# A fused image-and-text attention block with experts: order of the first maxima, the output weights and the second choice of tokens

## Chip, cores and metric
One Trainium2 chip, one core. The metric is the device time of one execution in microseconds (us); less is better. Beside it stand profiled executions, each with the span of its instructions.

## What is computed
The image (4, 5, 128, 128) is cut into 256 patches of 8x8x5 for each of the 4 images, projected to 256 features, normalised and scaled by `gamma`. 512 text tokens are appended (768 tokens), and attention and an expert layer follow, each with a residual:

```python
h = concat([norm(patches @ W) * gamma, txt], axis=1)          # (4, 768, 256)
x = rmsnorm(layernorm(h), norm_w)
q, k, v = x @ Wq, x @ Wkv[:, :1024], x @ Wkv[:, 1024:]        # 16 heads of 64
attn = softmax(mask_causal(q @ k.T / 8))
h = h + (sigmoid(x @ Wg) * (attn @ v)) @ Wout
z = layernorm(h)
probs = softmax(z @ gate_w)                                   # 8 experts
top_p, top_idx = top_k(probs.T, 192)                          # 192 tokens for each image and expert
y = gelu(z[top_idx] @ w1[e]) @ w2[e] * top_p
h = h + scatter_add(y, top_idx)
```

## The kernel before
**Precision.** Operands are split into a high part, rounded to the format of the matmul, and a low part, the rest; three products (high-high, low-high, high-low) are summed in PSUM (`three_terms`). ScalarE makes the high part (`*_hi`), VectorE or GpSimd (POOL) the low part by a subtraction (`*_lo`, `cut_low`).

**Attention.** 32 pairs of heads, n = 0 to 31, eight for each image. Every pair runs `first_head(n)` and `second_head(n)`, in which the order of work on each engine is written out by hand. A head has six pieces of a maximum pass (`max_piece`: scores by rows, VectorE takes row maxima; `join_maxima`; `turn_maxima` transposes them, ScalarE's `max_row` copies them and SyncE moves the row into `query_max`), six pieces of scores (`score_piece`), two exponentials for each piece on ScalarE, a low part `p_lo` on POOL (`low_part`), and the weighing of the values (`weigh_values`). The maxima of a head run half a pair ahead of its scores. Projections for pair n+2 are made in pair n (`project`, four pieces: two of q, two of k), and SyncE spreads them by twelve DMAs into `query_both`, `key_both`, `query_max`, `key_max` (`spread`; for pair 0 `first_spread`). The key spreads of pair n+1 stand ahead of `max_row(n, 1)` in SyncE's queue. The values of an image are 18 pieces, six token tiles by three groups of heads; for the first image the six tiles of the first group (`VALUES_FIRST`) are made ahead of pair 0. Two banks `pj_b` take all projections in turn; their order is worked out in `pj_numbers`. `Wout` is cut in pair 1: ScalarE's high parts ahead of the exponentials, POOL's low parts behind its `p_lo` pieces, eight of each.

**Start.** Filler matmuls (`keep_busy`) stand ahead of the token projection. The text rows are normalised first (`first_rows`), then the tokens: moments, root, scaling, `gamma`, second norm, `x_ready`. All constants share `const_in`. After the projections of pair 0 come four value pieces and the first projection of pair 1, then the maximum pass of head 0.

**Choice of tokens.** It runs for two images at a time (pass g = 0, 1). The probabilities go through memory and come back as rows of an image half, 384 wide; 24 rounds of eight maxima, their indices and a replacement (`top_step`) give 192 sorted values of either half. Then the second halves' 16 rows are moved by DMA to the partitions of the first (`move_second`), five VectorE steps take the better of the two sorted lists read against each other, and the result goes to memory (`store_best`) and back, spread over partitions (`load_picks`). POOL turns the indices to integers and gathers rows by indirect DMA (`fetch_rows`).

**Experts.** 16 jobs (pass, expert). Job j: gathered rows are transposed (`turn_rows`), `first_layer(j)` makes eight chunks, ScalarE applies gelu twice (high part and full), `second_layer(j, t)` makes three tiles, ScalarE multiplies by the probability (`weigh_rows`), POOL adds into the output by indirect DMA (`scatter_rows`). The next job's first layer stands ahead of this job's second layer on TensorE. Weights come on SyncE's queue (`load_weights`) and are cut in four pieces of 512 columns, high by `cut_high`, low by POOL (first two) and VectorE. Jobs take turns on two homes for W1 and two for W2; the W2 home of even jobs lies where the output weights were, that of odd jobs where the values were.

## Time and profile before

| | us |
|---|---|
| median of three runs | 1137.53 |
| lowest and highest | 1131.24, 1146.47 |
| profiled execution | 1141.61 |
| its span | 1139.8 |
| TensorE busy | 1050.6 |
| VectorE, ScalarE, POOL busy | 820.1, 708.1, 651.2 |

The span is the time from the first to the last instruction of the profiled execution. Busy times are of that execution. The granted clock is TensorE's, as a share of full speed.

### The profile page before, as it was taken

How to read it: one execution, taken by the hardware profiler on the slowest of the kernel's cores; microseconds unless marked ns; L12 is line 12 of the kernel's file. 1: busy time of each engine (PE TensorE's matmuls, PEld its weight loads, DVE VectorE, ACT ScalarE, POOL GpSimd, SP SyncE). 2: the span in 40 equal slices, each digit the busy share in tenths (PEclk: the TensorE clock that was granted, in tenths of full speed). 3: DMA queues.
4: the chain of work that ended last, by engine and by line, in shares of the span. 5: the costliest groups of instructions: out<-in, count | busy, mean ns of one | idle time of the engine just before them, and what ended most of it. 6: DMA issues, size and time to landing. Idle time of an engine off the chain costs nothing.

```text
span 1139.8 us, 27262 instructions
## 1 busy us (share of the span) xinstructions
PE 1050.6 (92%) x10314; PEld 897.5 (79%) x10315; DVE 820.1 (72%) x2353; ACT 708.1 (62%) x1628; POOL 651.2 (57%) x662
## 2 busy tenths in 40 slices
PE   7888998999999899999899998998889999799996
PEld 3667876788787688878678776776689999799996
DVE  5567678667858867776878898888575898366651
ACT  2376665676655667656566765567756867386862
POOL 0386655666645556755556664556916786544433
PEclk9899999999999999999999999999999999899998
DMA  5252221223432112433111232214235755665552
GB/s 169 71 122 60 72 53 41 67 53 64 106 88 52 43 47 55 90 89 89 43 46 44 51 75 66 74 47 120 68 103 150 199 168 125 170 166 161 145 139 28
DMA packets 86061, 103.08 MB, mean 90 GB/s; under 512 B 19930, under 2 KB 79194, under 8 KB 85930
## 3 DMA queue, kind: packets, MB, share of 16 engines
q1 hardware_dynamic: 68830, 81.82, 26.5%
q0 software_dynamic: 9488, 13.64, 6.4%
q10 hardware_dynamic: 7612, 5.88, 2.3%
q8 instruction: 82, 1.34, 0.5%
q14 instruction: 49, 0.40, 0.1%
HBM read 50.67 MB, written 12.73 MB: 56 GB/s over the span
## 4 chain that ended last, share of the span: by engine, by line
PE 62%; DVE 19%; ACT 6%; DMA 5%; issue 5%; POOL 2%; SPq 1%; ACTq 0%; DVEq 0%; POOLq 0%
PE pj_b L818 28%; PE mx_b L818 5%; PE st_b L818 4%; DVE mx_b L1637 4%; PE mx_b L848 4%; PE st_b L866 4%; PE st_b L870 4%; PE o_b L891 3%; PE o_b L895 3%; PE o_b L893 3%; DVE mx L1640 2%; PE tr_b L906 1%; POOL p_lo L728 1%; DVE mx L1646 1%; PE st_b L869 1%
## 5 line engine op out<-in xcount | busy, mean ns | idle before, releaser
L728 POOL TENSOR_TENSOR p_lo<-p,p_hi 128x512 f16<-128x512 f32 (+1 forms) x384 | 396.5, 1045 | 308.5 <-ACT p_hi L1332 306.4
L1331 ACT ACTIVATE p<-st_b 128x512 f32<-128x512 f32 (+1 forms) x384 | 207.7, 541 | 134.4 <-PE o_b L895 69.1
L1332 ACT ACTIVATE p_hi<-st_b 128x512 f16<-128x512 f32 (+1 forms) x384 | 208.6, 543 | 0.0
L1637 DVE CUSTOM_DVE_ANT_0 mx_b<-mx_b,mask_q 128x128 f32<-128x128 f32 (+3 forms) x384 | 163.8, 466 | 12.1 <-PE mx_b L848 11.9
L870 PE MATMUL st_b<-query_max,key_max 65*128 65x512 f16 (+3 forms) x512 | 158.0, 309 | 0.0
L866 PE MATMUL st_b<-query_both,key_both 128*128 128x512 f16 (+3 forms) x512 | 148.7, 310 | 4.7 <-ACT p_hi L1332 2.7
L891 PE MATMUL o_b<-v_hi,p_hi 128*128 128x65 f16 x1344 | 140.2, 195 | 8.2 <-DVE heads_out L1662 4.6
L848 PE MATMUL mx_b<-key_both,query_both 128*128 128x512 f16 (+3 forms) x512 | 126.5, 312 | 20.1 <-DVE mx L1637 11.0
L891 PEld LDWEIGHTS o_b<-v_hi,p_hi 128*128 128x128 f16 x1344 | 123.4, 98 | 23.4 <-DVE heads_out L1662 12.3
L893 PE MATMUL o_b<-v_lo,p_hi 128*128 128x64 f16 x1344 | 139.2, 193 | 0.0
L895 PE MATMUL o_b<-v_hi,p_lo 128*128 128x65 f16 x1344 | 139.1, 194 | 0.0
L893 PEld LDWEIGHTS o_b<-v_lo,p_hi 128*128 128x128 f16 x1344 | 123.8, 99 | 5.1 <-issue 0.3
L759 POOL DMA_INDIRECT out<-ys,ids x48 | 80.0, 1667 | 78.4 <-ACT ys L1447 65.6
L895 PEld LDWEIGHTS o_b<-v_hi,p_lo 128*128 128x128 f16 x1344 | 123.6, 98 | 0.0
L818 PE MATMUL pj_b<-w_hi,hT_hi 128*128 128x256 f32 x384 | 109.5, 285 | 5.1 <-DVE w_lo L529 3.7
L818 PE MATMUL pj_b<-w_hi,hT_lo 128*128 128x256 f32 x384 | 108.1, 281 | 0.0
L818 PE MATMUL pj_b<-w_lo,hT_hi 128*128 128x256 f32 x384 | 108.0, 281 | 0.0
L818 PE MATMUL pj_b<-xT_hi,wp_hi 128*128 128x384 f32 x256 | 102.5, 400 | 0.2
L1640 DVE TENSOR_REDUCE mx<-mx_b 128x1 f32<-128x512 f32 x128 | 86.4, 683 | 13.6 <-PE mx_b L848 12.4
L818 PE MATMUL pj_b<-xT_lo,wp_hi 128*128 128x384 f32 x256 | 87.9, 343 | 0.0
L818 PE MATMUL pj_b<-xT_hi,wp_lo 128*128 128x384 f32 x256 | 87.3, 341 | 0.0
L1412 ACT ACTIVATE w_hi<-w_raw 128x512 fp32r<-128x512 f32 x128 | 79.5, 635 | 12.3 <-DMA w_raw<-in_L_ffn_w 12.3
(217 smaller groups left out, 2968.3 us busy)
## 6 DMA issues: line engine op xcount, KB each, us to landing
w_raw<-in_L_ffn_w SPq DMA_DIRECT2D x60, 512.0 KB, 5.4
query_both<-cut_q_hi SPq DMA_DIRECT2D x128, 96.0 KB, 2.2
key_both<-cut_k_hi SPq DMA_DIRECT2D x64, 96.0 KB, 2.2
key_both<-cut_k_lo SPq DMA_DIRECT2D x64, 96.0 KB, 2.2
query_max<-cut_q_lo SPq DMA_DIRECT2D x64, 96.0 KB, 2.2
key_max<-cut_k_hi SPq DMA_DIRECT2D x64, 96.0 KB, 2.2
ffn_rows<-xn SPq DMA_DIRECT2D x4, 768.0 KB, 4.5
w_raw<-in_L_ffn_w ACTq DMA_DIRECT2D x4, 512.0 KB, 4.5
```

The lines of the kernel that those rows point to most:

```text
L728: pool.tensor_tensor(p_lo[:, hd, at:at + w], p32[:, e % RING32, 0:w], p_hi[:, hd, at:at + w], ALU.subtract).then_inc(p_lo_done, 1)
L818: mm = pe.matmul(dst, lhs[a], rhs[c], start=first and i == 0, stop=last and i == 2)
L848: mm = pe.matmul(mx_b[:, i % 2, at:at + w], query_both[:, u, hd, q * P:q * P + P], key_both[:, u, hd, k0:k0 + w], start=True, stop=True)
L866: pe.matmul(dst, key_both[:, u, hd, ks], query_both[:, u, hd, q0:q0 + w], start=True, stop=False)
L870: mm = pe.matmul(dst, key_max[0:65, u, hd, ks], query_max[0:65, u, hd, q0:q0 + w], start=False, stop=True)
L891: pe.matmul(o_v[:, q, 0:DH + 1], p_hi[:, hd, ps_], v_hi[:, j, head, :], start=first, stop=False)
L893: pe.matmul(o_v[:, q, 0:DH], p_hi[:, hd, ps_], v_lo[:, j, head, :], start=False, stop=False)
L895: mm = pe.matmul(o_v[:, q, 0:DH + 1], p_lo[:, hd, ps_], v_hi[:, j, head, :], start=False, stop=last)
L1331: act.activation(p32[:, e % RING32, 0:w], st_b[:, i % 2, 0:w], ACT.Exp, scale=SCALE)
L1332: act.activation(p_hi[:, hd, at:at + w], st_b[:, i % 2, 0:w], ACT.Exp, scale=SCALE).then_inc(st_free, 1)
L1637: r = dve.tensor_tensor_reduce(scores, scores, mask_q[:, 512 - w:512], 1.0, MASKED, ALU.add, ALU.max, mx[:, hd, col:col + 1])
L1640: r = dve.tensor_reduce(mx[:, hd, col:col + 1], scores, AX.X, ALU.max)
```

## The change
Six edits.
1. `gamma` has a semaphore of its own; the router weights (`gw`) are waited for at the first logits. `turn_x(0, 1)` and `(0, 3)` stand ahead of the token projection, with ScalarE's and VectorE's parts.
2. Of the first six value pieces, two (tiles 1 and 2) go into pair 0's first head, as do the two key projections of pair 1. The maximum pass of head 0 stands ahead of the low parts of two values and of all projections of pair 1 on VectorE; on TensorE two value pieces stand between its pieces.
3. The eight cuts of `Wout` are made in pairs 1 and 2, four in each.
4. In the choice, the second halves' 16 rows sit at partitions 32 to 47, a third DMA for each image fills partitions 16 to 31 with a copy of the first halves, and the second half is moved by a VectorE copy between partitions in place of a DMA. In pass 1 the result is not stored and loaded: TensorE transposes it by six small transposes, and VectorE copies it to `ids[1]` and `picks[1]`.
5. The two homes of W2 are swapped: even jobs where the values were, odd jobs where the output weights were. The cuts of W2 of job 0 move from among the gelus of job 1 to among those of job 0, and its four low parts from VectorE to POOL; so do the two of VectorE for job 7. VectorE's cuts of W1 of job 1 move from the end of pair 31 behind the hidden chunk 3 of job 0.
6. The last nine steps of the choice of pass 1 run ahead of the cuts of W1 of job 8.

```diff
-    VALUES_FIRST = (3, 4, 5, 0, 1, 2)
+    VALUES_FIRST = (3, 4, 5, 0)
+    VALUES_LATE = {"a": (1,), "b": (2,)}
...
         def on_pool(u):
-            return 2 if u <= 2 * E and u != unit(2, 0) else 0
+            if u in (unit(2, 0), unit(2, E - 1)):
+                return W_CUTS
+            return 2 if u <= 2 * E else 0
...
-               for u, home in enumerate(("wo_hi", "v_hi"))]
+               for u, home in enumerate(("v_hi", "wo_hi"))]
...
-                    if j == E - 2:
-                        move_second(1)
-                        store_best(1)
-                        load_picks(1)
...
                 fetch_rows(1)
                 cuts_low(1, 1)
+                cuts_low(2, 0)
...
-                            if n == 1 and NPIECE * hd + i < PAIRS:
-                                k = NPIECE * hd + i
+                            if n in (1, 2) and i % 3 == 0:
+                                k = PAIRS // 2 * (n - 1) + 2 * hd + i // 3
...
+                def turn_picks():
+                    pe.wait_ge(pick, MERGED * PASSES)
+                    for k in range(2):
+                        for i, (c0, w) in enumerate(((0, P), (P // 2, P), (P, P // 2))):
+                            at = (2 * i + k) * R
+                            mm = pe.transpose(tr_b[0:w, at:at + R], best[:, k, c0:c0 + w], ident[0:R, 0:R])
+                    mm.then_inc(picks_turned, 1)
...
# TensorE, ahead of pair 0
+                for i in (1, 3):
+                    turn_x(0, i)
                 pe.wait_ge(first_w_in, 32)
...
-                for i in VALUES_FIRST[:4]:
+                for i in VALUES_FIRST[:2]:
                     value_piece(0, i)
-                project(1, 0)
                 pe.wait_ge(spread_0, SPREAD_0)
-                for i in range(NPIECE):
+                for i in range(2):
                     max_piece(0, 0, i)
-                project(1, 1)
+                value_piece(0, VALUES_FIRST[2])
+                for i in range(2, 4):
+                    max_piece(0, 0, i)
+                value_piece(0, VALUES_FIRST[3])
+                for i in range(4, NPIECE):
+                    max_piece(0, 0, i)
                 turn_maxima(0, 0)
-                for i in (2, 3):
+                for i in (0, 1):
                     project(1, i)
...
# TensorE, first_head(0): project(1, 2) behind score_piece 1, project(1, 3) behind score_piece 3
+                    if n == 0:
+                        project(1, 2)
...
# ScalarE behind pair 31
                 outputs_hi(NP - 1, 0)
+                cut_high(2, 0, 0)
                 gelu(0, 2)
                 outputs_hi(NP - 1, 1)
+                cut_high(2, 0, 1)
                 gelu(0, 3)
+                cut_high(2, 0, 2)
                 gelu(0, 4)
+                cut_high(2, 0, 3)
...
# VectorE
                     elif k == PICKED + 2:
-                        dve.wait_ge(second_in, 16 * (g + 1))
+                        dve.tensor_copy(second[:], halves[R2:RT]).then_inc(pick, 1)
...
+                def spread_picks():
+                    half = P // 2
+                    dve.wait_ge(picks_turned, 1)
+                    for k, out in ((1, ids[1]), (0, picks[1])):
+                        a = tr_b[:, R * k:R * k + R].rearrange("p (b e) -> p b e", e=E)
+                        dve.tensor_copy(out[:, 0:TH:2, :], a)
+                        at = (2 + k) * R + E
+                        dve.tensor_copy(out[half:P, 1, :], tr_b[half:P, at:at + E])
+                        at = (4 + k) * R
+                        s = dve.tensor_copy(out[0:half, 1, :], tr_b[0:half, at:at + E])
+                        s.then_inc(ids_ready if k else weights_in, 1)
...
-                dve.wait_ge(const_in, CONSTS_IN)
+                dve.wait_ge(gamma_in, 16)
...
-                for i in VALUES_FIRST[:4]:
+                for i in VALUES_FIRST[:2]:
                     value_lo(0, i)
-                project_lo(1, 0)
                 for i in range(NPIECE):
                     max_piece(0, 0, i)
                 join_maxima(0, 0)
-                for i in (1, 2, 3):
+                for i in VALUES_FIRST[2:]:
+                    value_lo(0, i)
+                for i in (0, 1):
                     project_lo(1, i)
...
-                    top_steps_job(j, 1, 0, 6)
+                    top_steps_job(j, 1, 0, 9 if j == E - 2 else 6)
                     if j + 2 < JOBS:
                         cuts_low(1, j + 2)
-                    top_steps_job(j, 1, 6, 8)
+                    if j != E - 2:
+                        top_steps_job(j, 1, 6, 8)
                     if j == E - 2:
-                        for k in range(PICKED + 2, MERGED):
-                            top_step(1, k)
+                        spread_picks()
```

## Rows read from the trace of the kernel before

**Rows 1.** The page: busy time and share of TensorE, with its instructions.
```profile
PE 1050.6 (92%) x10314; PEld 897.5 (79%) x10315; DVE 820.1 (72%) x2353; ACT 708.1 (62%) x1628; POOL 651.2 (57%) x662
```

**Rows 2.** Table of stretches: length, busy us of each engine (instructions), granted clock, DMA.
```profile
73.00:89.00 16.00, 14.26 (x173) 10.13 (x169) 11.82 (x39) 13.44 (x33) 15.89 (x21) 1.00 0.43 88
89.03:92.13 3.10, 0.00 (x0) 0.03 (x1) 3.10 (x3) 0.00 (x0) 2.51 (x3) 0.91 0.00 0
92.13:95.00 2.87, 2.87 (x12) 2.56 (x13) 0.36 (x1) 1.70 (x4) 1.16 (x1) 0.50 0.00 1
825.20:838.20 13.00, 12.41 (x86) 12.02 (x86) 8.57 (x18) 7.04 (x18) 3.74 (x4) 1.00 0.30 112
980.49:984.58 4.09, 0.00 (x1) 0.00 (x1) 0.84 (x2) 0.51 (x2) 3.18 (x4) 0.74 1.04 367
984.58:992.70 8.12, 6.75 (x23) 6.28 (x24) 1.75 (x4) 2.84 (x7) 6.60 (x6) 0.50 0.65 127
1008.20:1120.00 111.80, 111.80 (x825) 111.62 (x823) 66.06 (x114) 79.90 (x180) 46.47 (x32) 1.00 0.54 141
```

**Rows 3.** Timeline of VectorE at the start: gamma's product, first text subtraction.
```profile
22.98 0.76 DVE L2198 TENSOR_TENSOR h_even<-h_even,gamma 128x256 f32<-128x256 f32 x2 [0.70 <-DMA gw<-in_L_ffn_gate_w]
...
23.65 0.61 DVE L1802 SCALAR_TENSOR_TENSOR xT_lo<-tr_b,nw,xT_hi 128x384 fp32r<-128x384 f32 x1
```

**Rows 4.** Chain of waits through pairs 0 and 1: start, length, what.
```profile
40.54 2.17 DMA query_max<-cut_q_lo
...
60.75 1.75 DMA query_max<-m_row
...
69.74 1.05 PE pj_b L818 x6
...
87.95 3.62 DVE mx L1646
```

**Rows 5.** Timeline of SyncE's DMA issues, pairs 0 and 1.
```profile
36.06 0.60 SPq L566 DMA_DIRECT2D key_both<-cut_k_lo  x1
...
54.25 0.60 SPq L484 DMA_DIRECT2D key_both<-cut_k_hi  x1
```

**Rows 6.** Timelines of VectorE and ScalarE: join of head 0's maxima, first exponential.
```profile
47.99 0.16 DVE L1646 TENSOR_TENSOR mx<-mx 128x2 f32<-128x2 f32 x1
...
55.22 0.60 ACT L1331 ACTIVATE p<-st_b 128x512 f32<-128x512 f32 x1 [0.32 <-PE st_b L870]
```

**Rows 7.** Timeline of POOL in pair 1.
```profile
88.61 0.72 POOL L783 TENSOR_TENSOR wo_lo<-stage,wo_hi 128x256 fp32r<-128x256 f32 x1
```

**Rows 8.** Chain of waits at attention's end, and one row of ScalarE's timeline.
```profile
849.34 1.95 DVE xn L1833 x6
...
851.73 5.95 DMA w_raw<-in_L_ffn_w
...
857.70 0.63 ACT L1412 ACTIVATE w_hi<-w_raw 128x512 fp32r<-128x512 f32 x1 [8.63 <-DMA w_raw<-in_L_ffn_w]
```

**Rows 9.** Chain of waits in jobs 6 and 7, and one row of POOL's timeline.
```profile
944.81 0.33 PE tr_b L1058 x3
...
966.27 1.90 DMA second<-halves
...
970.36 1.50 DMA picked_tokens<-best
...
972.55 3.00 DMA picks<-picked_tokens
...
979.45 5.08 DMA rows<-ffn_rows,ids
...
964.50 1.28 POOL L529 TENSOR_TENSOR w_lo<-w_raw,w_hi 128x512 fp32r<-128x512 f32 x1 [3.41 <-ACT w_hi L1412]
```

**Rows 10.** Timeline of VectorE in pair 29: steps of pass 0's choice.
```profile
787.95 1.20 DVE L1927 TENSOR_TENSOR keep<-halves,second 16x192 f32<-16x192 f32 x1
789.18 0.34 DVE L1929 TENSOR_TENSOR best<-halves,second 16x192 f32<-16x192 f32 x1
```

More of the change, by code:

```diff
@@ L354, in values_at @@
         def values_at(n, slot):
+            if n == 0:
+                return [(0, i) for i in VALUES_LATE.get(slot, ())]
             p = n % PAIRS
@@ L606, in load_router @@
                         b = PER_PASS * g + k
-                        for half in range(2):
-                            r = R * half + E * k
+                        for r0, half in ((0, 0), (R, 0), (R2, 1)):
+                            r = r0 + E * k
                             sp.dma_start(router[0][r:r + E, :].rearrange("e (t p) -> e t p", p=P),
@@ L1216, in _ @@
                     project_tokens(0, t)
[L1217 to L1219 removed]
+                keep_busy(36)
                 for i in (0, 2):
@@ L2177, in _ @@
                 first_rows((2, 3, 4, 5), 0).then_inc(x_first, 1)
+                dve.wait_ge(norm_w_in, 16 * DC)
+                for i in (1, 3):
+                    x_lo(0, i)
                 for t in range(NTI):
@@ L2199, in _ @@
                 s.then_inc(ln_0, 1)
-                dve.wait_ge(norm_w_in, 16 * DC)
-                for i in (1, 3):
-                    x_lo(0, i)
                 first_rows((0, 1), at + 2).then_inc(x_ready, 1)
@@ L2249, in _ @@
                 x2_variance(b)
-                for k in range(ROOT_STEPS - 2):
+                for k in range(ROOT_STEPS):
                     x2_root(b, k)
```

161 lines of the change are left out of this document (80 added, 81 removed).

## Prediction

> **What bounds the kernel now.** The profiled execution has a span of 1139.8 us. It was timed at 1141.61 us, so 1.8 us lie around the span, and the median of the three runs shown, 1137.53 us, is 4.1 us lower. I make the sum as a difference and take it from the median. TensorE is busy for 92% of the span [rows 1], so a change is worth what it takes out of TensorE's pauses. I looked for these in the table of stretches [rows 2] and for their makers in the chain of waits and the timelines of single engines.
>
> The reader is to see four places. (a) The start: one chain, DMA landings, ScalarE, VectorE and TensorE in turn, until the second head of pair 0 gets its row of maxima at 62.5 us [rows 4]. (b) Pair 1: TensorE stands still for 3.10 us and then runs at a granted clock of 0.50 for 2.87 us [rows 2]. (c) The turn from attention to the experts, where ScalarE stands 8.63 us for a weight DMA [rows 8]. (d) The turn from image pass 0 to pass 1: 4.09 us without a matmul and then 8.12 us at 0.50. Behind that, from 1008 us to 1120 us, TensorE is busy for all of 111.80 us [rows 2]. Nothing of the change can save or hide time there, but what comes earlier ahead of it ends earlier behind it.
>
> **Part 1, start until x is ready.** Gamma has a semaphore of its own. The row of the gamma product shows 0.70 us spent on the router weights, which now are first waited for at the routing of image 0. The two x_lo subtractions of the text move from between gamma and the image's row statistics to before the tokens, where VectorE waits for TensorE anyway: 0.61 us each, which overlap a little, so 1.06 [rows 3]. Against it the six transposes of the text now stand ahead of the token matmuls. Three take 0.33 us [rows 9], so up to 0.66 us; the filler matmuls ahead of them end about then and cover a part, I take 0.4. ScalarE's two copies move with them, into its wait for the tokens. Sum: 0.7 + 1.06 - 0.4 = **1.3 us earlier** (bounds 1.1 and 1.8). POOL's cut of the value weights waits for VectorE's pair cut and comes earlier by the same.
>
> **Part 2, first maximum pass.** All times here are on the old scale, part 1 not yet taken off. Before, the pass needed the fourth spread DMA (issued 36.06, some 2.17 to land, so 38.2) [rows 4, 5], but VectorE stood at the first projection of pair 1, which ScalarE could not copy before the last of the twelve DMAs landed at 42.7; the pass then took VectorE from 43.8 to the joined maxima at 48.1 [rows 4, 6], 4.3 us, half of it with TensorE at a low clock. After, the pass can start at 38.4 and ends at 42.9, since value pieces go between on TensorE and their VectorE halves wait. Transpose and copy 0.5, then 1.75 us for the row's DMA [rows 4], give 45.2. Two late values' cuts and two projections of 1.05 us each [rows 4] end at 45.5, and the scores of pair 0 start there, the first exponential at some 46.2; before, it came at 55.2 [rows 6]. But 4 pieces (two projections, two values) have gone into pair 0's first head, 4.1 us. So far the gain would be 5 us.
>
> It is not, because of what is next late. SyncE's queue holds pair 1's key DMAs behind the last projection (1,3), and behind these the second row of maxima. Projection (1,3) now stands after four maximum and four score pieces and two other pieces: 45.5 + 1.4 for the first four pieces + 2.1 for projection and value + 1.7 for the next four + 1.1 = 51.7 on TensorE. VectorE takes it only after maximum piece 5 and the join (53.9) and is done at 54.4; before, the key DMAs of this pair began at 54.25 [rows 5]. The sixth is issued some 3.2 us later and lands after 2.2: 59.8. TensorE has nothing from 54.4 on and waits 5.5 us. The row of maxima is issued at 58.3 and lands at 60.0, where before it landed at 62.5 [rows 4]. So 2.5 us earlier, with part 1 3.8 us. Then the clock: stops of 3.10 and 4.09 us were each followed by a granted clock of 0.50 [rows 2], so I expect it here too, over some 3 to 4 us (the shorter spell of rows 2 lasts 2.87), which costs half, 1.5 to 2 us, of a stage where TensorE is busy; I take 1.9. **Parts 1 and 2: 1.9 us gained** (bounds 0 and 4.5).
>
> **Part 3, output weights over two pairs.** At 87.95 VectorE's join of two columns takes 3.62 us [rows 4]. POOL runs nearly without a gap, 15.89 us of the 16.00 before [rows 2], with 0.72 us cuts of wo between its p_lo pieces [rows 7]. Four of the eight cuts go to pair 2: 4 x 0.7 = 2.8 us less POOL work in pair 1, most of it before 88 us. POOL then catches up with ScalarE near 88.3, the join takes its turn there, and the 3.10 us stop goes. So does the low clock, worth half of 2.87, 1.4 us [rows 2]. What is next late is the transpose of the maxima, which then follows its predecessor directly. In pair 2 the four cuts, POOL's 2.8 us and ScalarE's copies, lie beside more TensorE work; I charge 0.5 for joins that meet them. **4.0 us gained** (bounds 1.5 and 5).
>
> **Part 4, W2 homes and cuts, attention's end.** The first W2 now goes where the values were, free once the last weighted sum is done, instead of to the output weights' home. ScalarE's four cuts go among the first gelus, where it is busy for only 7.04 us of 13.00 [rows 2] and 2.2 us of cuts come; POOL, idle until 851, takes the four low parts. So the second layer's first tile no longer waits for VectorE, and VectorE reaches xn about 2.3 us earlier than 849.34 [rows 8]: ScalarE's eight cuts among the gelus of job 1 are four (2.1 us less), and VectorE's last cut, 0.68 us, is gone. The cover: SyncE issues the next W2 behind the store of xn, at 851.73, 5.95 us to land, and ScalarE stands 8.63 us for it with the weighing of rows behind [rows 8]. This remains; it is only 2.3 us earlier. TensorE, earlier still, now waits about 2.7 us for it. The nearest stop, 3.10 us, was followed by the low clock [rows 2]; I count half of its price, 0.9 of 1.7 us. VectorE's cut of W1, moved among the hidden chunks, may wait for POOL's pieces of 1.3 us [rows 9]; four chunks of slack cover it. **1.4 us gained** (bounds 0.3 and 2.3).
>
> **Part 5, the choice.** Removed between 966.27 and 984.5: the move of the second halves 1.90, the store 1.50, the load 3.00 and 0.7 to its second issue [rows 9]. Added: one VectorE copy (0.35, as its 16-row neighbours [rows 10]), six small transposes (0.7, by the rate of three at 0.33 [rows 9]) and three tiny VectorE copies to the ids (0.5, an estimate: half of a 0.34 us step each). If VectorE ran freely the best would be ready at 968.8. But all four low parts of W2 7 are POOL's now, 1.28 us each [rows 9], at just this time. In the earlier pass the same steps took 0.34 or 1.20 us in turn, beside POOL [rows 10]. So of six dependent steps two or three wait for a POOL piece: 966.3 + 2.4 + 2.6 = 971.3 instead of 970.34. TensorE, free at 970.5, waits for them: transposes until 972.1. VectorE has two W1 cuts ahead of the spreading, ids at about 973.4, against 975.8. The two gathers' DMAs then land 2.4 us earlier, at 982.1 instead of 984.5, while TensorE works on job 7 until 981.2. A stop of 4.09 is 0.9, and the low clock goes: half of the 8.12 us [rows 2] would be 4.1, but TensorE has only 6.75 us of work in them, so 3.4. Landing 2.4 us earlier and 3.4 make **5.8 us gained** (bounds 3 and 9: 9 if VectorE isn't held up, 3 if three pieces hold it and the landing stays slow). Nothing waits behind SyncE any more, whose next weights leave earlier.
>
> The Trainium skill, page "SBUF — State Buffer", section "Who interferes with whom", states that a VectorE instruction with two SBUF inputs and a GpSimd one that reads SBUF exclude each other for a whole instruction, and that a plain copy may do so too. The steps of 1.20 us beside POOL [rows 10] agree. That speaks against moving cuts to POOL here; by it the lock holds for the new copy also, whereas a sum without it would make this part 8 to 9 us.
>
> **Sum.** 1.9 + 4.0 + 1.4 + 5.8 = 13.1 us. 1137.5 - 13.1 = **1124.4 us**, 1.2% less. Two per cent, 22.7 us, is about what a measurement of this kernel can tell from no change.
>
> **Rivals.** (1) *Small gain.* POOL and VectorE meet more often than I count: join held in pair 2 (part 3 gives 1.5), three or more pieces within the choice (part 5 gives 3), the waits in parts 2 and 4 end in low clock. 0.5 + 1.5 + 0.3 + 3 = 5.3: 1132. For it: steps at 1.20 us in rows 10; against: four of ten steps there ran undisturbed. Chance 0.27. (2) *Large gain.* The key DMAs get their data a little earlier and the clock stays up: 4 + 5 + 2.3 + 8 = 19: 1118. Against it: each stop above 3 us in rows 2 was followed by 0.50. Chance 0.16. (3) *Slower.* The 5.5 us stop in pair 0 throws the clock to 1.2 GHz, and pair 1, with its many short waits, does not bring it back. TensorE has 14.26 us of work in 16 us there [rows 2], so every microsecond of low clock costs nearly half of one; from some 26 us of it on, all 13 us are gone, and at 30 us the kernel is slower, 1140. The longest low spell in rows 2 is 8.12 us. Chance 0.04. The forecast has 0.53, its own range 1119 to 1129.
>
> The range reaches to rival 1 and nearly to rival 2 and holds what the median itself may move (runs shown lie 15 us apart): 1113 to 1135. Faster by over 2% (below 1114.8): the far end of rival 2, 0.07. Slower by over 2%: 0.02. Within: 0.91.
>
> **What would show it.** Part 1: gamma's product no longer released by the router weights. Part 2: scores of pair 0 about 10 us earlier, then a TensorE stop over 4 us, ended by a key DMA, and a clock of 0.50. Part 3: no join above 1.5 us in pair 1. Part 4: ScalarE still stands over 6 us for w_raw. Part 5: ids about 2.4 us earlier relative to job 6's end, POOL pieces between VectorE's steps, and full clock in job 8. The forecast is wrong if the stop in part 2 is filled, or if a step of the choice holds TensorE for several us ahead of job 7.

## The result, and the profile after

The changed kernel takes 1134.33 us (median of 20 runs, 1130.46 to 1137.49), the kernel before 1142.88 us (20 runs, 1131.24 to 1146.47). The ratio is 0.9931 with a 95% interval from 0.9917 to 0.9945: 7.9 us less (6.3 to 9.5), where 13.1 was forecast. The change is faster, but by less than the 2% that the chances speak of.

The forecast of 1124.4 us was 9.9 us too low. Of these, 5.35 lie in its starting point: three runs had given the kernel before a median of 1137.53 us, twenty runs give 1142.88. The other 4.6 are the change itself, which took 8.6 us off the median (7.9 by the ratio) instead of 13.1. The wide range, 1113 to 1135, holds the result near its end; the forecast's own range, 1119 to 1129, does not. The profiled execution was timed at 1131.23 us, with a span of 1129.4, against 1139.8 before.

**Pair 0.** First the page's busy line and the table of stretches, with the columns of [rows 1] and [rows 2]: the two stops of pair 0 and what follows them, pair 1, the stops at attention's end and between the image passes, and the busy stretch behind them.

```profile
PE 1044.6 (92%) x10322; PEld 893.6 (79%) x10323; DVE 819.2 (73%) x2355; ACT 708.5 (63%) x1628; POOL 658.1 (58%) x667
...
54.12:59.45 5.33, 0.00 (x0) 0.03 (x1) 0.40 (x2) 1.40 (x5) 2.60 (x3) 0.91 0.63 140
60.25:63.25 3.00, 0.00 (x1) 0.00 (x1) 1.08 (x6) 0.00 (x0) 0.00 (x0) 0.50 0.94 322
63.25:68.70 5.45, 5.45 (x32) 3.44 (x33) 1.30 (x3) 2.58 (x6) 2.25 (x2) 0.50 0.26 57
73.00:89.03 16.03, 14.16 (x185) 10.51 (x184) 9.99 (x34) 11.97 (x30) 12.81 (x16) 1.00 0.40 90
850.88:853.34 2.46, 0.00 (x0) 0.00 (x0) 0.00 (x0) 1.04 (x3) 0.34 (x1) 1.00 1.11 382
977.21:978.72 1.51, 0.00 (x1) 0.03 (x1) 1.02 (x2) 0.58 (x2) 1.51 (x1) 1.00 0.87 320
997.00:1108.00 111.00, 111.00 (x810) 110.82 (x809) 65.37 (x113) 79.60 (x180) 45.42 (x31) 1.00 0.54 143
```

The scores of pair 0 are early, as forecast. In ScalarE's timeline the first exponential stands at 46.00, 9.2 us earlier than in [rows 6], where some 10 were forecast:

```profile
46.00 0.60 ACT L1359 ACTIVATE p<-st_b 128x512 f32<-128x512 f32 x1 [0.34 <-PE st_b L879]
```

Then TensorE stands still twice, in its timeline:

```profile
59.45 0.80 PE L857 MATMUL mx_b<-key_both,query_both 128*128 128x128 f16 x3 [5.34 <-issue]
63.25 0.61 PE L875 MATMUL st_b<-query_both,key_both 128*128 128x512 f16 x1 [3.00 <-DMA query_max<-m_row]
```

The first stop, 5.34 us, is the 5.5 of the forecast. Its line names no releaser, but it ends with pair 1's keys: the last key DMA was issued at 57.10 and took 2.26 us to land, until 59.36. The second was not forecast. The chain of waits shows it as a transfer of one 1.5 KB row that takes 5.46 us, where [rows 4] have 1.75 (the time that a DMA takes is counted from its issue, at 57.74 here, to its landing):

```profile
57.10 0.60 SPq L493
57.74 5.46 DMA query_max<-m_row
63.25 0.61 PE st_b L875
```

What is different around it stands in POOL's timeline. The last line is the 1 MB load of the output weights; POOL issues it behind its low parts of head 0, and these are early now. In the kernel before it went out at 63.2 us, after the row had landed; now at 56.76, ahead of it.

```profile
55.28 1.53 POOL L736 TENSOR_TENSOR p_lo<-p,p_hi 128x512 f16<-128x512 f32 x2 [2.44 <-ACT p_hi L1360]
56.76 1.12 POOL L795 DMA_DIRECT2D stage<-in_L_attn_Wout  x1
```

**Pair 1.** The longest wait of the join is gone. VectorE's timeline has, where [rows 4] had 3.62 us:

```profile
91.03 0.32 DVE L1677 TENSOR_TENSOR mx<-mx 128x2 f32<-128x2 f32 x1
```

**Attention's end.** The chain of waits, and the row of ScalarE that answers to [rows 8]:

```profile
844.14 2.03 DVE xn L1864 x6
...
846.61 5.67 DMA w_raw<-in_L_ffn_w
...
852.30 0.63 ACT L1440 ACTIVATE w_hi<-w_raw 128x512 fp32r<-128x512 f32 x1 [7.75 <-DMA w_raw<-in_L_ffn_w]
```

**The choice.** VectorE's steps, then the chain from them into the next job, and POOL's pieces beside the steps and its first gather:

```profile
961.45 0.35 DVE L1954 COPY second<-halves 16x384 f32<-16x384 f32 x1
961.83 1.35 DVE L1956 TENSOR_TENSOR keep<-halves,second 16x192 f32<-16x192 f32 x1
963.21 1.34 DVE L1958 TENSOR_TENSOR keep<-halves,second 16x192 f32<-16x192 f32 x1
964.59 1.34 DVE L1960 TENSOR_TENSOR best<-halves,second 16x192 f32<-16x192 f32 x1
965.97 0.34 DVE L1962 TENSOR_TENSOR best<-keep 16x192 f32<-16x192 f32 x1
966.35 0.34 DVE L1964 TENSOR_TENSOR best<-best,second 16x192 f32<-16x192 f32 x1
...
966.75 0.48 PE tr_b L1078 x6
967.23 0.77 issue
968.00 8.41 PE pj_b L827 x72
...
961.63 4.10 POOL L540 TENSOR_TENSOR w_lo<-w_raw,w_hi 128x512 fp32r<-128x512 f32 x3 [0.67 <-ACT w_hi L1440]
969.36 1.01 POOL L755 DMA_INDIRECT rows<-ffn_rows,ids  x1 [3.63 <-issue]
```

Three of the steps last 1.34 us, each as long as a piece of POOL, the others 0.34. No store and no load stand between the best and the ids any more, and no gather ends a stop: the one ahead of job 8 is 1.51 us and waits for VectorE, where 4.09 us stood.

**Time by stage.** Six marks divide a profiled execution: ScalarE's copies of the maxima rows of pair 0, 1 and 2 (first head each) and of pair 31 (second head), VectorE's cast of the indices in the choice of pass 1, and ScalarE's weighing of the first tile of job 8. The lengths between them, in us:

| kernel | start to pair 0 | to pair 1 | to pair 2 | to pair 31 | to the cast | to job 8 | to the end |
|---|---|---|---|---|---|---|---|
| before | 49.36 | 20.42 | 22.76 | 714.32 | 158.44 | 46.42 | 128.03 |
| changed | 42.68 | 30.39 | 19.26 | 712.38 | 155.74 | 40.23 | 128.69 |
| changed, second profile (e15) | 41.84 | 30.05 | 19.40 | 717.40 | 157.52 | 41.89 | 128.43 |

Pair 1's mark stands at 69.78 before and at 73.07 and 71.89 after: the kernel is 2.1 to 3.3 us later there, where 1.9 earlier was forecast. All that it gains comes behind this mark.

A part of this scatter has a known place. Pair 0's mark moves from 41.5 to 43.1 us between kernels that are alike up to there, and the first matmul of the token projection moves with it, from 13.97 to 15.52, mostly because the filler matmuls ahead of it end sooner or later. Counted from that matmul, pair 0's mark comes after 27.51 to 27.65 us in all sixteen profiled executions that have part 2, after 33.24 without it (e3), and after 35.15 in the kernel before. TensorE's timeline, the kernel before first, shows this matmul and the six transposes of the text that now stand ahead of it, 0.66 us:

```profile
14.21 4.16 PE L933 MATMUL pj_b<-first_w,img 80*128 80x256 f32 x16
...
14.48 0.49 PE L970 MATMUL tr_b<-ident,xn 128*128 128x128 f32 x3
...
15.14 4.08 PE L942 MATMUL pj_b<-first_w,img 80*128 80x256 f32 x16
```

Counted in this way, pair 1's mark comes at 55.57 before and at 57.93 and 57.58 after: 2.0 to 2.4 us later, and up to 0.66 more if the transposes are charged in full.

The stage up to pair 31 is touched by the change only at its start, and differs by 5 us between two executions of one kernel; the last section comes back to that.

### The profile page after: what moved, and what is told of

It is laid out like the page before. It is cut to its first block, busy times and chain, and to the rows that moved or that the text cites. A ratio compares the mean times of both kernels' runs of the same rounds, so it can differ in the third digit from the quotient of the medians.

```text
span 1129.4 us, 27285 instructions
## 1 busy us (share of the span) xinstructions
PE 1044.6 (92%) x10322; PEld 893.6 (79%) x10323; DVE 819.2 (73%) x2355; ACT 708.5 (63%) x1628; POOL 658.1 (58%) x667
## 3 DMA queue, kind: packets, MB, share of 16 engines
q8 instruction: 82, 1.34, 0.5%
## 4 chain that ended last, share of the span: by engine, by line
PE 68%; DVE 20%; ACT 5%; issue 4%; DMA 1%; POOL 1%; SPq 0%; ACTq 0%; DVEq 0%; POOLq 0%
PE pj_b L827 30%; PE mx_b L827 5%; PE st_b L827 5%; PE mx_b L857 4%; PE st_b L875 4%; DVE mx_b L1668 4%; PE st_b L879 4%; PE o_b L900 3%; PE o_b L904 3%; PE o_b L902 3%; DVE mx L1671 2%; PE tr_b L915 2%; PE st_b L878 1%; DVE xn L1864 1%; ACT p_hi L1360 1%
## 5 line engine op out<-in xcount | busy, mean ns | idle before, releaser
L900 PEld LDWEIGHTS o_b<-v_hi,p_hi 128*128 128x128 f16 x1344 | 123.6, 98 | 23.9 <-DVE heads_out L1693 12.5
L1671 DVE TENSOR_REDUCE mx<-mx_b 128x1 f32<-128x512 f32 x128 | 86.4, 683 | 14.3 <-PE mx_b L857 13.1
L878 PE MATMUL st_b<-mask_k,ident_b 128*128 128x128 bf16 x384 | 84.2, 219 | 0.0
```

The costliest lines, as they stand in the source:

```text
L900: pe.matmul(o_v[:, q, 0:DH + 1], p_hi[:, hd, ps_], v_hi[:, j, head, :], start=first, stop=False)
L1671: r = dve.tensor_reduce(mx[:, hd, col:col + 1], scores, AX.X, ALU.max)
```

## The experiments

All ratios are to the kernel before, with its runs on the same chip as the experiment's.

**e1, the output weights' load later.** The load moves from behind head 0 into head 1:

```diff
                         for i in range(NPIECE):
                             low_part(n, hd, i)
+                            if n == 0 and hd == 1 and i == 1:
+                                pool.wait_ge(v_w_cut, 2)
+                                pool.dma_start(stage_o, Wout.rearrange("(k p) n -> p k n", p=P)).then_inc(o_w_in, 16)
...
-                        if n == 0 and hd == 0:
-                            pool.wait_ge(v_w_cut, 2)
-                            pool.dma_start(stage_o, Wout.rearrange("(k p) n -> p k n", p=P)).then_inc(o_w_in, 16)
```

> The changed kernel, but POOL issues the 1 MB load of the output weights after its second piece of head 1 of pair 0 (some 66 us) instead of at 56.8 us. Theory A (this load fills the DMA engines while the row of maxima, 1.5 KB, tries to land): the row's landing falls from 5.46 us to 1.7 to 2.3, the scores of head 1 start near 59.5 instead of 63.25, the pause of 3.00 us behind 60.25 is gone; 3.5 us less and 1 to 3 more if the low clock is shorter: ratio to the kernel before 0.987 to 0.990. Theory B (the row queues behind the six key DMAs of its own queue, whose last is issued 0.64 us ahead of it): landing still over 4 us, ratio 0.993 as the changed kernel.

Measured: ratio 0.9896 (0.9870 to 0.9922). The table of stretches, and in the timelines of TensorE and POOL the keys' stop, the first score behind it with no wait for the row, and the load:

```profile
59.15:65.00 5.85, 5.85 (x34) 3.58 (x35) 2.56 (x9) 2.37 (x5) 2.90 (x3) 0.50 0.40 93
...
59.15 0.80 PE L857 MATMUL mx_b<-key_both,query_both 128*128 128x128 f16 x3 [5.22 <-issue]
59.74 0.63 PE L875 MATMUL st_b<-query_both,key_both 128*128 128x512 f16 x1
...
64.31 1.12 POOL L790 DMA_DIRECT2D stage<-in_L_attn_Wout  x1
```

The row was issued at 57.55, 0.65 us behind the last key just as before, and was there by 59.74, so within 2.2 us. Theory A holds and B falls: it is the load, not the row's own queue. From pair 0's mark to pair 1's it is now 26.99 us instead of 30.39 (30.05 in e15, whose row was as late and whose second stop was 3.10 us).

**e2, the row ahead of the keys.** SyncE's order in pair 0:

```diff
                         spread(sp, 0, n + 1)
+                        if n == 0:
+                            max_row(0, 1)
                         spread(sp, 1, n + 1)
-                    max_row(n, 1)
+                    if n > 0:
+                        max_row(n, 1)
```

> The changed kernel, but SyncE issues the second row of maxima of pair 0 ahead of pair 1's key DMAs. The row has been ready since 54.2 us, so it should be issued at about 54.2, before the output weights' load at 56.8, and land 1.75 us later, at 56; TensorE then has a pause of about 2 us instead of 5.34 + 3.00, and the low clock of 10.2 us is gone or down to 3.4. Both theories on the landing expect that. Pair 1's keys come 0.8 us later, which its first scores may show as up to 0.8 us. Ratio 0.984 to 0.988. If instead the low clock came from elsewhere than these pauses, it stays and the ratio is 0.990.

Measured: 0.9926 (0.9906 to 0.9946). The expectation missed. The row left at 53.27, but now the load, in POOL's timeline, met the keys, whose last left at 57.15; TensorE's timeline shows what they took:

```profile
55.76 1.12 POOL L798 DMA_DIRECT2D stage<-in_L_attn_Wout  x1
...
64.19 0.80 PE L860 MATMUL mx_b<-key_both,query_both 128*128 128x128 f16 x3 [11.07 <-issue]
```

The last key was there 7.0 us after its issue. The victim changed and the price stayed: one stop of 11.07 us instead of 5.34 and 3.00.

**e3, part 2 undone.** The order of maximum pass, late values and pair 1's projections as before, all else as changed:

```diff
-    VALUES_FIRST = (3, 4, 5, 0)
-    VALUES_LATE = {"a": (1,), "b": (2,)}
+    VALUES_FIRST = (3, 4, 5, 0, 1, 2)
...
```

> The changed kernel with only the order of the first maximum pass, the late values and pair 1's projections put back as before; gamma's own semaphore, the two early subtractions, the output weights over two pairs, the choice by TensorE and W2's homes stay. If part 2 cost what the two traces show (3.3 us later at pair 1 in place of 1.3 earlier), this kernel is faster than the changed one by 4 us: ratio 0.989 to 0.990, low clock at 43.8 back, none of 10 us at 58. If part 2 had gained the forecast 0.6 us and the loss lay elsewhere (the text's transposes, gamma), it is no faster: 0.993 or 0.994.

Measured: 0.9900 (0.9875 to 0.9925), faster than the changed kernel by 3.5 us by the ratios, though the two intervals still touch. Marks: 48.26 and, 21.47 later, 69.73, against 73.07. So part 2 costs 3.3 us in this pair of profiles and 2.2 against the second profile of the changed kernel; counted from the first token matmul it is 3.2 and 2.9. Pair 0's mark is 1.1 us earlier than before.

**e4, part 3 undone.** All eight cuts of the output weights in pair 1:

```diff
-    if n in (1, 2) and i % 3 == 0:
-        k = PAIRS // 2 * (n - 1) + 2 * hd + i // 3
+    if n == 1 and NPIECE * hd + i < PAIRS:
+        k = NPIECE * hd + i
```

> The changed kernel with the output weights cut in pair 1 alone again. If the split gained the 4.0 us that the two traces show between pair 1's and pair 2's first maximum copies, this kernel is 4 us slower: ratio 0.9965, with a join of over 3 us at VectorE in pair 1 and TensorE at 0.50 behind it. Rival: the join was long because of where pair 1 stood against POOL; with pair 1 3.3 us later it meets nothing, and the ratio stays 0.993.

Measured: 0.9952 (0.9937 to 0.9968), 2.4 us slower than the changed kernel's ratio, where 4 was expected; the intervals of the two leave 0 to 5 open, so the marks decide. From pair 1's mark to pair 2's it is 22.71 us, as before (22.76), against 19.26. VectorE's timeline has the long join back, at a place where pair 1 is 3.5 us later than before, so the rival falls:

```profile
91.27 3.84 DVE L1677 TENSOR_TENSOR mx<-mx 128x2 f32<-128x2 f32 x1
```

**e5, row first, load later, TensorE's scores ahead of the keys.**

```diff
+                    if n == 0:
+                        pe.wait_ge(spread_m[1], 16)
+                        score_piece(0, 1, 0)
+                        score_piece(0, 1, 1)
+                        weigh_values(0, 0, (0, 1, 2))
+                        score_piece(0, 1, 2)
                     if more:
                         pe.wait_ge(spread_q, spread_count(n + 1))
```

> The changed kernel with three edits of pair 0: the output weights' load issued late as in e1, the second row of maxima issued ahead of pair 1's keys as in e2, and TensorE's first three score pieces and first weighted sums of head 1 ahead of its wait for those keys. In e2 the load of the output weights hit the keys instead of the row; with it late both should land in about 2 us: row at 56, keys at 59.5. TensorE's stop of 5.2 us becomes two short ones, about 2 us each, and the low clock is at most 3.4 us. 2 to 4 us less than e1: ratio 0.986 to 0.988. If the keys are still late for another reason, the maximum pieces wait and the ratio stays at 0.990.

Measured: 0.9907 (0.9886 to 0.9929). The two stops were 1.92 and 5.13 us, so the expected gain over e1 did not come: the last key, issued at 57.90, took 5.1 us. Two things were in flight beside it. POOL's second piece of head 1 had come early too, so the load went out at 59.1; and ScalarE had issued three image transfers from 56.2 on. e9 takes the first of them away.

**e9 and e10, the load later still (fifth piece), and fillers in the stops.** To e5 they add only `i == 4` in place of `i == 1`, and in e10 six and five filler matmuls.

> As e5, but with the output weights' load after POOL's fifth piece of head 1 instead of its second, since in e5 that piece itself had come earlier and the load, issued at 59.1, met the last keys, issued at 57.9. If the collision of this load with whatever is landing is the cause, the keys now land 2.2 us after 57.9 as in e1, TensorE's stop of 5.13 us there becomes 2, and pair 1's first maximum copy comes 26 to 27.5 us behind pair 0's first or earlier (30.18 in e5, 26.99 in e1): ratio 0.986 to 0.989. If not, the stop stays at 5 us and the ratio at 0.9907.

> e9 with 6 and 5 filler matmuls (512 columns) in the two stops that are left, ahead of the row and ahead of the keys. If the stops cause the low clock, none or at most 3.4 us of it is left near 57 us and another 1 to 2 us are gained: ratio 0.985 to 0.987. If what is next late is VectorE's maxima, as e8's new stop of 1.19 us at the turning of the maxima suggests, the gain is under 0.5 us.

Measured: 0.9994 (0.9973 to 1.0014) and 1.0007 (0.9984 to 1.0030). Both expectations missed, for two reasons. The stop for the keys stayed at 5.11 us with the load far away, and the last key took 5.7 us. What was beside the keys now were ScalarE's three image transfers of 64 KB, which it issues between the exponentials and which had moved from 61.9 us in e1 to 56.06. That these hold the keys is argued from their place; no run moves them alone. And the load, issued at 74.1 beside pair 1's next transfers, took 9.1 us, while ScalarE stood for its first cut:

```profile
56.06 0.68 ACTq L467 DMA_DIRECT2D img<-in_x  x2
...
83.24 0.42 ACT L1369 ACTIVATE wo_hi<-stage 128x256 fp32r<-128x256 f32 x1 [8.40 <-DMA stage<-in_L_attn_Wout]
```

TensorE stood 7.69 us for that in e9 and 10.04 in e10. So these two don't price the order that e5 meant to try. One thing can be read: from pair 0's mark to pair 1's, e9 takes 30.12 us with a low clock from 56.1 to 69.8 us, e10 29.62 with the clock kept up by its fillers until 65.3 and low for 3.4 us. That is 0.5 us less, hardly more than the 0.3 by which two executions of the changed kernel differ here. It does not price the low clock as a whole: much of e9's lies in the stop itself, where TensorE has nothing to do.

**e8 and e16, fillers in the keys' stop.** e1 with 20 filler matmuls ahead of the wait for the keys:

```diff
+    if n == 0:
+        pe.wait_ge(st_free, 5)
+        keep_busy(20)
```

> The changed kernel with the output weights' load late as in e1, and 20 filler matmuls (512 columns, the kind already used at the start, result unused) in TensorE's stop ahead of pair 1's keys, 0.22 us each at full clock, 4.3 us in all. If the stop causes the low clock behind it, the clock stays at 1.00 there and the kernel gains half of e1's 6.8 us of low clock as far as TensorE is busy, 2 to 3 us: ratio 0.987 to 0.988, first maximum copy of pair 1 near 67.5 against 69.49 in e1. If the low clock comes from load or elsewhere, it stays and the ratio is 0.990.

> e8 once more, beside the changed kernel on one chip: ratio 0.985 to 0.989, and 0.4 to 0.8% faster than e15.

Measured: 0.9866 (0.9841 to 0.9892) and 0.9872 (0.9843 to 0.9900). In the table of stretches TensorE is busy, the clock falls for a part of the fillers and is whole behind them:

```profile
55.90:60.90 5.00, 5.00 (x17) 1.96 (x16) 0.00 (x0) 0.05 (x1) 1.35 (x2) 0.66 0.50 117
61.00:68.50 7.50, 7.50 (x73) 5.42 (x71) 5.10 (x16) 5.11 (x10) 4.60 (x5) 1.00 0.33 74
```

With the stop filled, the low clock is 3.4 us instead of the 6.8 of e1, and it is over before the fillers are, so it was the empty stop that kept the clock low behind it. But the 2 to 3 us expected from that did not come: pair 1's mark comes 26.89 and 26.86 us behind pair 0's, against 26.99 in e1. TensorE's timeline of e8 shows why:

```profile
55.69 6.18 PE L1236 MATMUL st_b<-mask_q,ident_b 128*128 128x512 bf16 x20 [1.14 <-ACT p_hi L1363]
61.70 0.49 PE L857 MATMUL mx_b<-key_both,query_both 128*128 128x128 f16 x3
```

The fillers were to take 4.3 us and took 6.18, part of them at half the clock. The last key was there at 60.03, but its first matmul waited for the fillers until 61.70. From this matmul to pair 1's mark it is 8.31 us in e8 and in e16, and 10.34 in e1. So the whole clock gave back 2.0 us, and the late start took them. Behind it there is also a new stop of 1.2 us, for VectorE's maxima. The timing is better than e1's by 0.3%, within both intervals, so whether the fillers help beyond the load's move stays open; a smaller number of them was not tried.

**e11, the load earlier,** behind POOL's first piece of head 0.

> The changed kernel with the output weights' load issued earlier, after POOL's first piece of pair 0's first head (some 48 us), so that it lands by 56 and meets the query DMAs, which nothing waits for yet, and the image loads. By the collision theory the row of maxima, issued at 57.7, lands in about 1.8 us and the ratio is that of e1, 0.989 to 0.991; if the row is slow by its own keys ahead of it in the queue, its landing stays above 4 us and the ratio 0.993.

Measured: 0.9913 (0.9887 to 0.9939), load issued at 48.0 us and landing 10.9 us later. The row cost no stop, but pair 1's keys took 3.4 to 3.9 us to land instead of 2.0 to 2.3, and the stop for them was 6.94 us instead of 5.34. So the row's own landing time can't be read here, as the expectation meant to; it is only known to be over before the keys'. The price is smaller than with the load at 56.76 and larger than with the load late: 27.80 us between the marks.

**e13 and e14, the keys' projection early,** with the load late as in e1 (e13) and where the change has it (e14):

```diff
                     if n == 0:
                         project(1, 2)
+                        project(1, 3)
...
-                    if n == 0:
-                        project(1, 3)
                     value_pieces(n, "b")
...
+                    if n == 0:
+                        project_lo(1, 2)
+                        project_lo(1, 3)
                     max_piece(n, 1, 2)
```

> e1 (output weights' load late) with the last projection of pair 1 made directly behind the last but one, and VectorE's two halves of them ahead of its third maximum piece, so that pair 1's key DMAs are issued near 50 to 51 instead of 54. If those keys are what is next late in pair 0, as forecast, TensorE's stop of 5.2 us falls to 2 us or less, now ended by the row, the low clock behind it to 3.4 us or none, and pair 1's first maximum copy comes 22 to 25 us behind pair 0's first (26.99 in e1): ratio 0.984 to 0.987. If VectorE's maxima are as late as the keys, the stop moves to the turning of the maxima and the ratio stays at 0.989.

> The same projections early, but the output weights' load as in the changed kernel, at about 57. The keys have landed by then; the row is issued right behind the maxima, near 54.2, and lands before the load starts. If the collision is only a matter of what is in flight at 57, this is as good as e13 (within 0.15%), and the collision costs nothing; if the load delays something else in pair 1 (the queries' or keys' next DMAs), it is 0.3% worse than e13.

Measured: 0.9864 (0.9829 to 0.9898) and 0.9867 (0.9833 to 0.9901). Between the marks it is 22.57 and 23.41 us, against 26.99 in e1. e13's keys all leave by 54.3, ahead of the row, and the chain of waits has in place of the long stop only:

```profile
55.85 1.76 DMA query_max<-m_row
...
63.41 1.81 DVE mx L1674
```

The row takes 1.76 us again, and the table of stretches gives a granted clock of 1.00 for the whole of 50 to 75 us. So the keys were what is next late, as forecast, and behind them VectorE's maxima. e14 is level with e13 in time: once keys and row have landed, the load at 57.4 costs little, 0.8 us between the marks of these two profiles. These two beat both kernels.

**e15, the changed kernel again,** on the chip of e13, e14 and e16.

> The changed kernel itself, on the same chip as e13, e14 and e16: ratio 0.993, row of maxima landing in over 5 us, a low clock of about 10 us in pair 0. Its profile tells how much the number of short low-clock spells moves from one execution to the next.

Measured: 0.9923 (0.9895 to 0.9950), median 1135.41 us (1129.76 to 1138.39), where e13 has 1127.29 (1125.54 to 1127.63), e14 1127.38 and e16 1127.10. The runs of e13 and of the changed kernel don't overlap: 8.1 us, as much as the whole change had brought.

**e6, part 4 undone;** W2's homes and cuts and the order at attention's end as before:

```diff
-    for u, home in enumerate(("v_hi", "wo_hi"))
+    for u, home in enumerate(("wo_hi", "v_hi"))
...
```

> The changed kernel with W2's homes, its cuts and the order at attention's end as before (the low parts of W2 7 are again two on POOL and two on VectorE). The two traces show part 4 worth 2.7 us, where the forecast had 1.4: ratio 0.9955 if it is worth that, 0.9943 by the forecast. If the two VectorE cuts of W2 7 hold the choice less than POOL's four pieces do, up to 1.5 us come back and the ratio is 0.993 to 0.994.

Measured: 0.9927 (0.9905 to 0.9949), level with the changed kernel, where 1.4 us slower or more was expected, or up to 1 us with the rival. From pair 31 to the cast it takes 157.60 us, and 158.44 before, where the sixteen profiled executions with part 4 have 155.70 to 157.52, their median 156.3. Part 4 gives 1.3 to 2.1 us there by that median, though e6's single profile lies only 0.1 us above the slowest of the sixteen. It takes back some 0.6 behind job 8: that stage is 128.03 us before and 127.95 in e6, and 128.43 to 128.75 in every kernel with the new homes. What makes these 0.6 us was not looked into. e6 also has two of W2 7's low parts on VectorE again, as e12 below, and takes 43.62 us from the cast to job 8, more than the changed kernel, so its ratio does not price part 4 alone.

**e7, part 5 undone,** the choice by store and loads again:

```diff
-                        turn_picks()
...
+                        move_second(1)
+                        store_best(1)
+                        load_picks(1)
```

> The changed kernel with the choice made through the stores and loads again. The two traces show the choice by TensorE worth 6.3 us (forecast 5.8): ratio 0.9986, a stop of about 4 us at TensorE between image passes and a granted clock of 0.50 behind it. Rival: the gain came from W2 7's cuts on POOL and stays: 0.994.

Measured: 0.9979 (0.9958 to 1.0001), 5.5 us slower than the changed kernel's ratio. From the cast to job 8 it is 48.84 us, against 40.23 and 41.89, with a stop of 7.06 us at TensorE where 4 was expected. The rival falls: with W2 7's cuts still on POOL, this is even 2.4 us slower than before, since two held steps now stand ahead of the store. The chain of waits:

```profile
966.06 1.50 DMA picked_tokens<-best
...
968.25 3.00 DMA picks<-picked_tokens
...
975.15 5.43 DMA rows<-ffn_rows,ids
```

**e12, two of W2 7's low parts on VectorE again.**

```diff
-            if u in (unit(2, 0), unit(2, E - 1)):
-                return W_CUTS
-            return 2 if u <= 2 * E else 0
+            return 2 if u <= 2 * E and u != unit(2, 0) else W_CUTS if u == unit(2, 0) else 0
```

> The changed kernel with two of the four low parts of W2 7 on VectorE again. If POOL's pieces are what holds the choice's steps (three of 1.34 us where the others take 0.34), at least one falls to 0.34, the best is ready 0.5 to 2 us earlier against the last full job, and the ratio is 0.991 to 0.993. Rival: VectorE's own two cuts, 0.7 to 1.3 us each, stand ahead of the steps or of the ids and take it back: 0.993 to 0.995.

Measured: 0.9942 (0.9917 to 0.9966). VectorE's timeline shows one held step, beside the one piece that POOL still has:

```profile
961.65 0.35 DVE L1952 COPY second<-halves 16x384 f32<-16x384 f32 x1
962.04 1.34 DVE L1954 TENSOR_TENSOR keep<-halves,second 16x192 f32<-16x192 f32 x1
963.41 0.35 DVE L1956 TENSOR_TENSOR keep<-halves,second 16x192 f32<-16x192 f32 x1
```

The best is ready 3.25 us after the copy's start instead of 5.24. But TensorE then stands 2.30 us ahead of job 7's second layer, until 969.11, where the changed kernel had 0.77; VectorE's last own cut ends at 969.01. From cast to job 8 it takes 42.64 us. The rival holds: POOL's pieces do hold the steps, and taking them away gains nothing.

## Why the prediction was wrong, and where it was right

The direction was right and the mechanisms of parts 1, 3 and 5 were. The size was off because part 2 had the wrong sign, and in part because the choice, part 5, gave less than its sum in most executions.

**Part 1** was forecast at 1.3 us. Pair 0's mark comes 1.1 us earlier in e3, but this mark moves by 1.5 us from one execution to the next. Counted from the first token matmul it is 33.24 us instead of 35.15, so 1.9 us, of which the six transposes ahead of that matmul take back up to 0.66: at least 1.2. Gamma's product waits for no DMA any more. Right, in mechanism and size.

**Part 2 is the step that failed.** Its sum was 2.5 us earlier scores of head 1 less 1.9 for the low clock. The prediction issued the row at 58.3, which is 57.0 with part 1 taken off, and let it land 1.75 us later, the time that its row shows from a moment without the load. The issue was near (57.74), the landing was not. The prediction followed SyncE's queue, but not POOL's: the output weights' load hangs on the same low parts that it made 9 us earlier. It went out just ahead of the row, the row took 5.46 us, and TensorE had a second stop of 3.00 us. The sum had nothing for this. e1 moves the load alone, and pair 1's mark comes 3.4 us nearer to pair 0's; by the ratios it is 4 us. The Trainium skill, page "DMA: Bandwidth & Descriptors", section "Rules for kernel authors", says that DMAs issued from SP, ACT and GpSimd run on the same 16 engines and interleave. By this rule the load would matter to SyncE's row, and the runs agree: 5.46 us with it, under 2.2 without.

Without the collision parts 1 and 2 stand at 0.3 us gained (e1's mark of pair 1 at 69.49 against 69.78), or 1.1 counted from the first token matmul: within the bounds of 0 and 4.5, but short of 1.9. The other terms were near. The first score of head 1 in e1 comes 2.8 us earlier than before, or 3.6 counted from that matmul, for 3.8. Between it and pair 1's mark 2.5 us were lost, where 1.9 were taken off for the clock. The clock was right as a mechanism, a stop of 5.34 us followed by 0.50. It lasted longer than the 3 to 4 us forecast, 10.2 us, until 68.7, and 6.8 in e1, but a part of that lies in the stops. Its price in e1, read against e8 and e16, is 2.0 us. Where the last half microsecond goes was not traced; VectorE's maxima are the next to be late there.

The keys were forecast well. The first key DMA was due at 54.4, 53.1 with part 1, and went out at 54.03, 1.15 us earlier than before when both are counted from the first token matmul; the stop was 5.34 us for 5.5. What the early scores of head 0 win is lost to them: the pass and the exponentials end earlier, and the next pair's keys hardly do.

**Part 3**: 4.0 forecast, 3.4 to 3.5 between the marks of pair 1 and pair 2, and e4 has the old 22.7 us back with a join of 3.84. The longest join of pair 2, behind its mark, grew from 0.51 to 1.13 us, where 0.5 was charged. Right, in mechanism and size.

**Part 4**: 1.4 forecast. The second W2's DMA left 3.0 us earlier against pair 31's mark (2.3 forecast), TensorE's stop is 2.46 (2.7 forecast), ScalarE still stands 7.75 for it. The low clock behind this stop, which the forecast counted at half its price, came in all sixteen executions that have part 4, for 3.4 us; the kernel before has one of the same length there. The profiles give 1.3 to 2.1 up to the cast (2.7 between the two profiles first compared) and take 0.6 back at the end; the timing of e6 shows no difference. The size isn't settled within its forecast bounds.

**Part 5**: 5.8 forecast, 4.5 to 6.2 between cast and job 8, and 5.5 by e7 (the intervals allow about 3 more or less). From the cast to the last step 6.2 us passed where the forecast had 6.0, with three held steps; the ids were complete 7.9 us behind the cast for 8.1. The spread of the gain goes with the clock. Fourteen profiled executions have the new choice and its cuts as changed. In three of them, the first profile of the changed kernel among these, the clock stays whole from the cast to job 8, and they take 40.2 to 40.4 us. In the other eleven it is at 0.50 for 3.4 us, and they take 41.7 to 42.5. So what the forecast counted on, a clock that stays up, came in few executions; the middle of the fourteen, 41.8 us, gives 4.6. The Trainium skill, page "SBUF — State Buffer", section "Who interferes with whom", which the forecast weighed there, has VectorE instructions with two SBUF inputs contend with GpSimd instructions that read SBUF. The trace agrees: steps with two inputs each lasted 1.34 us beside POOL's three pieces and 0.35 beside none (e12). The one-input copy lasted 0.35 as well, but it had started 0.18 us ahead of POOL's piece (961.45 against 961.63), so no run here shows whether it would be held.

**The sum**: parts 3 to 5 were forecast at 11.2. By the marks and their repeats they give 3.4 to 3.5, 0.7 to 1.5 and 4.5 to 6.2, in all 8.6 to 11.2. The forecast had 1.9 gained in parts 1 and 2, where 2.1 to 3.3 are lost: that is 4.0 to 5.2 us, most of the 5.2 by which the 7.9 fall short of 13.1. Added up, these marks give 5.3 to 9.1 us. Of the rivals, the small gain came nearest in time, but only in part by its mechanism: three steps of the choice were held, as it had it, but the choice did not fall to 3, the join of pair 2 was not held for long, and the lost time came from a transfer that no rival names.

## What to carry to other kernels

When a change makes a stretch of work earlier, list every transfer that hangs on that work, on every engine's queue, and lay them beside the small transfers that others wait for: here a 1.5 KB row took 5.46 us beside a 1 MB load and 1.76 without it, and the load's place decided who paid (row, keys, or the cut that needs it). Then look at what the next pair needs first, since an earlier pass is worth only as much as its next input: moving one projection brought 4 us where moving the whole pass had brought next to none. And a landing time read where no large load is in flight, as the 1.75 us here, can be far too short where one is.

## What the hardware showed beside that

Two profiled executions of the same changed kernel differ by 7.2 us in their span, and that of e16, whose kernel differs only in pair 0, lies lower still. Their spans are 1129.4, 1136.6 and 1125.5 us, and the mean granted clocks 0.985, 0.974 and 0.989.

Between pair 2 and pair 31 these three run the same code, in 712.38, 717.40 and 709.56 us, with the granted clock at 0.50 for 13.7, 30.7 and 6.8 us in all. Most of these stretches stand within 2 us behind stops of TensorE of 0.9 to 1.7 us (one in e15 stands behind a stop of 0.6). Every execution has such stops at nearly the same places, counted from pair 2's mark; only some of them are followed by a low clock, and not the same ones each time. Here is one such stop and what follows it, in the table of stretches of the changed kernel's two executions:

```profile
175.81:177.34 1.53, 0.00 (x0) 0.00 (x1) 1.53 (x4) 1.09 (x2) 0.59 (x2) 1.00 0.00 0
177.34:180.00 2.66, 2.43 (x21) 2.06 (x22) 2.64 (x11) 0.00 (x0) 0.83 (x1) 1.00 0.00 0
```
```profile
174.76:176.30 1.54, 0.01 (x2) 0.01 (x1) 1.54 (x4) 1.08 (x2) 0.60 (x2) 0.99 0.00 0
176.30:179.00 2.70, 2.70 (x14) 2.70 (x14) 2.42 (x10) 0.00 (x0) 0.82 (x1) 0.50 0.00 0
```

Between e15 and e16, 23.9 us more of low clock went with 7.8 us more time, about a third of a microsecond for each, in a stage where TensorE waits a part of its time anyway. A straight line through all eighteen profiled executions has the same slope, 0.31. A difference of a few microseconds between two whole spans says nothing for that reason; marks around the stage that was touched, and ratios over many runs, do.
